# A fused graph-convolution and attention kernel: another order of jobs before the first graph, beside the last one, and between

## The diff under test

- `FIRST` and `SECOND` are plans of their own for iterations -2 and -1; `PLAN` remains for the others and is changed: S2 and H2 of the next graph stand earlier, Q1 stands in pair 4 (was 1), H1 stands whole in pair 15, AX is split over pairs 12 to 14. The two S3 products stand in pair 5, as before.
- The weights are turned and split in iteration -2 for the most part, and the GCN weights one pair earlier.
- Graph 0's x is loaded first, its adjacency in four column blocks with a semaphore each, and AX waits for chunks of x.
- The output has four buffers (was two), the soft-max ring five (was six); the stores of tiles 1 and 2 stand ahead of the second half's query copy.
- In iterations 15 and 16 scores are made ahead of the transposes in each pair, masks are taken ahead of the rest, and for graph 15 VectorE copies two of four transposed tiles (was one).
- The first layer norm follows its products by pair and no longer stands at fixed pairs.

```diff
@@ PLAN
-    0: [(1, H1, 1, 2), (1, H1 + 1, 1, 2)],
-    1: [(0, Q1, 0, 1), (1, S2, 0, 1)],
-    2: [(1, S2 + 1, 0, 1), (1, H2, 0, 2)],
-    3: [(1, H2 + 1, 0, 2), (1, H2, 2, 4)],
-    4: [(1, H2 + 1, 2, 4)],
+    0: [(1, S2, 0, 1)],
+    1: [(1, S2 + 1, 0, 1), (1, H2, 0, 2)],
+    2: [(1, H2 + 1, 0, 2)],
+    3: [(1, H2, 2, 4), (1, H2 + 1, 2, 4)],
+    4: [(0, Q1, 0, 1)],
...
-    12: [(1, K1, 0, 1), (2, ADJ_T + 3, 0, 1)],
-    13: [(2, AX, 0, 4)],
-    14: [(2, AX + 1, 0, 2)],
-    15: [(2, AX + 1, 2, 4), (2, H1, 0, 1), (2, H1 + 1, 0, 1)],
+    12: [(2, AX, 0, 3), (2, ADJ_T + 3, 0, 1)],
+    13: [(1, K1, 0, 1), (2, AX, 3, 4), (2, AX + 1, 0, 2)],
+    14: [(2, AX + 1, 2, 4)],
+    15: [(2, H1, 0, 1), (2, H1 + 1, 0, 1), (2, H1, 1, 2), (2, H1 + 1, 1, 2)],
...
+FIRST = {
+    8: [(2, ADJ_T, 0, 1)],
+    9: [(2, AX, 0, 1), (2, ADJ_T + 1, 0, 1)],
+    10: [(2, AX, 1, 2), (2, ADJ_T + 2, 0, 1)],
+    11: [(2, AX, 2, 3), (2, ADJ_T + 3, 0, 1)],
+    12: [(2, AX, 3, 4), (2, AX + 1, 0, 4)],
+    13: [(2, H1, 0, 1), (2, H1 + 1, 0, 1), (2, H1, 1, 2), (2, H1 + 1, 1, 2)],
+    14: [(2, S2, 0, 1), (2, S2 + 1, 0, 1)],
+    15: [(2, H2, 0, 2), (2, H2 + 1, 0, 2)],
+}
+SECOND = {
+    0: [(1, H2, 2, 4), (1, H2 + 1, 2, 4)],
+    1: [(1, S3, 0, 1), (1, S3 + 1, 0, 1)],
+    2: [(1, OUT3, 0, 1), (1, OUT3 + 1, 0, 1)],
+    3: [(1, OUT3 + 2, 0, 1), (1, OUT3 + 3, 0, 1)],
+    4: [(2, ADJ_T, 0, 1), (2, ADJ_T + 1, 0, 1)],
+    5: [(1, X_T, 0, 1), (1, X_T + 1, 0, 1)],
+    6: [(2, AX, 0, 2)],
+    7: [(1, K0, 0, 1), (1, Q0, 0, 1)],
+    8: [(1, V, 0, 1)],
+    9: [(1, V + 1, 0, 1), (2, ADJ_T + 2, 0, 1)],
+    10: [(1, K1, 0, 1), (2, ADJ_T + 3, 0, 1)],
+    11: [(2, AX, 2, 4)],
+    12: [(2, AX + 1, 0, 2)],
+    13: [(2, AX + 1, 2, 4)],
+    14: [(2, H1, 0, 1), (2, H1 + 1, 0, 1)],
+    15: [(2, H1, 1, 2), (2, H1 + 1, 1, 2)],
+}
...
-QKVO = ((1, (-1, 0), (-1, 1)), (0, (-1, 1), (-1, 3)), (2, (-1, 2), (-1, 4)), (3, (-1, 4), (-1, 5)))
-GCN_AT, ORDER_BIASES_AT, BIASES_AT = (-2, 12), (-2, 12), (-2, 13)
+QKVO = ((1, (-2, 13), (-2, 13)), (0, (-2, 14), (-2, 14)), (2, (-2, 14), (-2, 15)), (3, (-1, 0), (-1, 5)))
+GCN_AT, ORDER_BIASES_AT, BIASES_AT = ((-2, 11), (-2, 12), (-2, 12)), (-2, 11), (-2, 12)
...
-    SOFT = 6
+    SOFT = 5
...
-        out_sb = sb("out_sb", [P, 2, F])
+        out_sb = sb("out_sb", [P, NT, F])
...
+        def by_vector(g, slot):
+
+            return slot % GROUP == 0 or (g == B - 1 and slot % GROUP == 2)
...
@@ sync
-            sp.dma_start(adj_in[:], adj_v[0]).then_inc(adj_loaded, 16)
             sp.dma_start(x_in[:], x_v[0]).then_inc(x_loaded, 16)
+            for t in range(NT):
+                sp.dma_start(adj_in[:, :, t * P:(t + 1) * P], adj_v[0, :, :, t * P:(t + 1) * P])\
+                    .then_inc(first_adj_loaded[t], 16)
...
                 store((b, -1), 0)
                 stack_group(b - 1, 1, "k")
-                stack_group(b - 1, 1, "q")
                 copy_v(b - 1, 1)
                 store((b, -1), 1)
                 store((b, -1), 2)
+                stack_group(b - 1, 1, "q")
                 store((b, -1), 3)
...
@@ tensor, iteration
-                    turn(b, first)
-                    out_product(b, second)
-                    turn(b, second)
-                    context(b, second)
-                    turn_reciprocals(b, second)
-                    scores(b, first)
-                    scores(b, second)
+                    if b >= B - 1:
+
+                        scores(b, first)
+                        turn(b, first)
+                        scores(b, second)
+                        out_product(b, second)
+                        turn(b, second)
+                        context(b, second)
+                        turn_reciprocals(b, second)
+                    else:
...
@@ vector, normalise2
-                if (n := due(graph, 16 * NT // 2, 16 * (t // 2))) is not None:
-                    dve.wait_ge(out_stored[t % 2], n)
+                if (n := due(graph, 16, 0)) is not None:
+                    dve.wait_ge(out_stored[t], n)
@@ vector, iteration
-                    if p in NORM1_PAIRS:
-                        normalise1((b, 1), NORM1_PAIRS.index(p))
...
+                    if outs and outs[-1][1] == NT - 1:
+                        normalise1((b, 1), 0)
+                    if p > 0 and OUT3 + NT - 1 in [j for _, j in jobs_in(b, p - 1)]:
+                        normalise1((b, 1), 1)
```

More of the change, by code:

```diff
@@ L52 @@
     11: [(1, V, 0, 1), (1, V + 1, 0, 1), (2, ADJ_T + 2, 0, 1)],
-    12: [(1, K1, 0, 1), (2, ADJ_T + 3, 0, 1)],
-    13: [(2, AX, 0, 4)],
-    14: [(2, AX + 1, 0, 2)],
-    15: [(2, AX + 1, 2, 4), (2, H1, 0, 1), (2, H1 + 1, 0, 1)],
-}
-FIRST_PAIR = min(p for p in PLAN for off, *_ in PLAN[p] if off == 2)
+    12: [(2, AX, 0, 3), (2, ADJ_T + 3, 0, 1)],
+    13: [(1, K1, 0, 1), (2, AX, 3, 4), (2, AX + 1, 0, 2)],
+    14: [(2, AX + 1, 2, 4)],
+    15: [(2, H1, 0, 1), (2, H1 + 1, 0, 1), (2, H1, 1, 2), (2, H1 + 1, 1, 2)],
+}
+FIRST = {
[26 more added lines that the diff above has]
+}
 RELU_JOBS = (H1, H1 + 1, H2, H2 + 1)
@@ L68 @@
 SPLIT_X_SLOTS, LO_OF_X_SLOTS = (2, 4), (4, 5, 6, 7)
-NORM1_PAIRS = (7, 8)
 RESIDUAL_SLOTS, X_WITH_BIAS_SLOTS = (8, 9, 10, 11), (16, 18, 20, 22)
-QKVO = ((1, (-1, 0), (-1, 1)), (0, (-1, 1), (-1, 3)), (2, (-1, 2), (-1, 4)), (3, (-1, 4), (-1, 5)))
-GCN_AT, ORDER_BIASES_AT, BIASES_AT = (-2, 12), (-2, 12), (-2, 13)
+QKVO = ((1, (-2, 13), (-2, 13)), (0, (-2, 14), (-2, 14)), (2, (-2, 14), (-2, 15)), (3, (-1, 0), (-1, 5)))
+GCN_AT, ORDER_BIASES_AT, BIASES_AT = ((-2, 11), (-2, 12), (-2, 12)), (-2, 11), (-2, 12)
 DRAIN_SLOTS = NORM2_LAG - 3
@@ L92, in gcn_attention_kernel @@
     STACK_DMAS = 2 * TERMS
-    SOFT = 6
-    VECTOR_HEAD, ACT_COPIES = 0, GROUP - 1
+    SOFT = 5
     x_v = x.rearrange("b (t p) f -> b p t f", p=P)
@@ L180, in gcn_attention_kernel @@
         x_loaded, adj_loaded = sem("x_loaded"), sem("adj_loaded")
+        first_adj_loaded = [sem(f"first_adj_loaded{t}") for t in range(NT)]
         mask_loaded = [sem(f"mask_loaded{t}") for t in range(NT)]
@@ L183, in gcn_attention_kernel @@
         v_ready = [sem(f"v_ready{g}") for g in range(GROUPS)]
-        out_stored = [sem(f"out_stored{k}") for k in range(2)]
+        out_stored = [sem(f"out_stored{t}") for t in range(NT)]
         x_hi, x_lo, xb_ready, res_ready = sem("x_hi"), sem("x_lo"), sem("xb_ready"), sem("res_ready")
@@ L227, in pairs @@
             if b == -2:
-                return range(FIRST_PAIR, PAIRS)
+                return range(min(FIRST), PAIRS)
             return range(DRAIN_SLOTS // 2 if b == B else PAIRS)
         def units_in(b, pair):
-            return [((b, off), j, lo, hi) for off, j, lo, hi in PLAN[pair] if b < B and exists((b, off))]
+            plan = {-2: FIRST, -1: SECOND}.get(b, PLAN)
+            return [((b, off), j, lo, hi) for off, j, lo, hi in plan.get(pair, []) if b < B and exists((b, off))]
         def jobs_in(b, pair):
@@ L268, in bank_for @@
             return job_ps[bank_of[b + off, j]]
[L270 to L275, removed]
+        def by_vector(g, slot):
+            return slot % GROUP == 0 or (g == B - 1 and slot % GROUP == 2)
+        vector_copied, scalar_copied = {}, {}
+        for g in range(B):
+            for slot in range(SLOTS):
+                n = g * SLOTS + slot + 1
+                vector_copied[g, slot] = sum(by_vector(*divmod(k, SLOTS)) for k in range(n))
+                scalar_copied[g, slot] = n - vector_copied[g, slot]
         def split_target(j):
@@ L355, in store @@
                     sp.wait_ge(out_ready, n)
-                    sp.dma_start(out_v[b + off, :, t, :], out_sb[:, t % 2, :]).then_inc(out_stored[t % 2], 16)
+                    sp.dma_start(out_v[b + off, :, t, :], out_sb[:, t, :]).then_inc(out_stored[t], 16)
             def iteration(b):
@@ L387, in _ @@
                 iteration(b)
-            for k in range(2):
-                n = due((B - 1, 0), 16 * NT // 2, 16 * NT // 2)
-                sp.wait_ge(out_stored[k], n)
+            for t in range(NT):
+                sp.wait_ge(out_stored[t], 16 * B)
         @block.tensor
@@ L430, in job @@
                     pe.wait_ge(job_done, ended[previous])
-                if j == ADJ_T:
-                    pe.wait_ge(adj_loaded, due(graph, 16, 16))
+                if j < AX and starting(graph):
+                    pe.wait_ge(first_adj_loaded[j], 16)
+                elif j == ADJ_T:
+                    pe.wait_ge(adj_loaded, due(graph, 16, 0))
                 if starting(graph):
@@ L449, in job @@
                 elif j < H1:
-                    if j == AX and lo == 0:
-                        pe.wait_ge(x_hi, due(graph, 2, 2))
-                        pe.wait_ge(x_lo, due(graph, NT, NT))
+                    if j == AX:
+                        pe.wait_ge(x_hi, due(graph, 2, (hi + 1) // 2))
+                        pe.wait_ge(x_lo, due(graph, NT, hi))
                     f = j - AX
@@ L515, in turn @@
                 pe.wait_ge(probs_ready, due(graph, SLOTS, k + 1))
```

(51 more changed lines are left out.)

## What the kernel has to compute

```python
# GCN, per graph
x1 = relu(adj @ (x @ W1) + b1)
x2 = relu(adj @ (x1 @ W2) + b2)
x3 = adj @ (x2 @ W3) + b3
x = layernorm(x + x3)
# attention, 8 heads of 32
q, k, v = (x @ W.T + b for W, b in ((Wq, bq), (Wk, bk), (Wv, bv)))
scores = (q @ k.T) * 32 ** -0.5 * (adj + adj)
ctx = softmax(scores) @ v
x = layernorm(x + ctx @ Wo.T + bo)
```

## The kernel as it stood

| | |
|---|---|
| median of 3 runs | 1214.74 us (1212.23 to 1215.84) |
| profiled execution | 1217.85 us, span 1216.0 us |
| TensorE busy (PE) | 1172.0 us, 96% |
| VectorE busy (DVE) | 922.1 us, 76% |
| ScalarE busy (ACT) | 774.2 us, 64% |
| GpSimd busy (POOL) | 331.7 us, 27% |
| DMA traffic | 129.99 MB, mean 107 GB/s |
| TensorE granted clock, mean | 0.987 of full speed |

### One profiled run, no edit

One profiled execution on the slowest core, in us unless ns is written; L12 is line 12 of the kernel. 1 busy time (PEld: TensorE's weight loads), 2 busy tenths in 40 slices (PEclk: granted clock), 3 DMA queues, 4 the chain that ended last, 5 costly groups with the idle time before them and its releaser, 6 DMA issues.

```text
span 1216.0 us, 29969 instructions
## 1 busy us (share of the span) xinstructions
PE 1172.0 (96%) x10706; PEld 1010.5 (83%) x10706; DVE 922.1 (76%) x2607; ACT 774.2 (64%) x1764; POOL 331.7 (27%) x906
## 2 busy tenths in 40 slices
PE   6779999999999999999999999999999999999987
PEld 5668888888888888888888888888888888888765
DVE  3547778787777878788787877878777787877776
ACT  3136667667576666666666666766757666666665
POOL 4103132231323223132231413223141322312131
PEclk8889999999999999999999999999999999999989
DMA  6093955919376490946729295591938649093760
GB/s 212 1 163 46 177 85 71 184 31 184 55 145 113 62 189 26 189 64 102 155 47 187 38 179 79 76 182 33 186 49 158 99 65 189 23 140 62 111 99 18
DMA packets 91585, 129.99 MB, mean 107 GB/s; under 512 B 7336, under 2 KB 42288, under 8 KB 91440
## 3 DMA queue, kind: packets, MB, share of 16 engines
q1 hardware_dynamic: 91440, 128.09, 59.2%
HBM read 44.18 MB, written 8.39 MB: 43 GB/s over the span
## 4 chain that ended last, share of the span: by engine, by line
PE 89%; DVE 3%; DMA 3%; ACT 2%; issue 1%; SPq 1%; POOL 0%; POOLq 0%; DVEq 0%; ACTq 0%
PE job L403 43%; PE turn L525 17%; PE ctx_ps L550 10%; PE score L508 9%; PE ctx_ps L578 4%; PE ctx_ps L561 3%; PE job L447 2%; DMA q_stack<-q_l 1%; DVE hids_l L845 1%; PE job L480 1%; ACT y L638 1%; DMA out<-out_sb 1%; DVE hids_h L843 1%; SPq L338 1%; DMA x_in<-in_x 1%
## 5 line engine op out<-in xcount | busy, mean ns | idle before, releaser
L626 ACT ACTIVATE probs<-probs,shift 128x512 f32<-128x512 f32 x512 | 365.8, 717 | 66.0 <-POOL shift L954 65.8
L724 DVE CUSTOM_DVE_ANT_0 probs<-score,mask 128x512 f32<-128x512 f32 x512 | 332.4, 687 | 85.7 <-PE score L508 82.8
L954 POOL TENSOR_SCALAR shift<-rowmax 128x1 f32<-128x1 f32 x512 | 109.6, 214 | 710.6 <-DVE rowmax L724 709.3
L525 PE MATMUL turn<-ident,probs 128*128 128x128 f32 x2048 | 280.6, 274 | 8.4 <-ACT probsT L614 7.4
L525 PEld LDWEIGHTS turn<-ident,probs 128*128 128x128 f32 x2048 | 239.2, 141 | 38.4 <-ACT probs L626 11.0
L614 ACT ACTIVATE probsT<-turn 128x512 f32<-128x512 f32 x384 | 226.1, 589 | 64.7 <-PE turn L525 64.7
L508 PE MATMUL score<-k_stack,q_stack 128*128 128x512 f32 x512 | 185.4, 441 | 8.5 <-DMA q_stack<-q_l 6.3
L550 PE MATMUL ctx_ps<-probsT,v_use 128*32 128x128 f32 x4096 | 139.2, 277 | 0.0
L550 PEld LDWEIGHTS ctx_ps<-probsT,v_use 128*32 128x32 f32 x4096 | 104.6, 110 | 21.9 <-issue 21.8
L648 ACT ACTIVATE prod_h<-job 128x512 fp32r<-128x512 f32 x96 | 57.4, 598 | 86.6 <-PE job L403 86.6
L638 ACT ACTIVATE y<-job,b_cols 128x512 f32<-128x512 f32 x64 | 44.0, 687 | 103.6 <-PE job L403 103.6
(11 more groups left out here) (102 smaller groups left out, 2459.8 us busy)
## 6 DMA issues: line engine op xcount, KB each, us to landing
adj_in<-in_adj SPq DMA_DIRECT2D x16, 1024.0 KB, 16.2
mask<-in_adj SPq DMA_DIRECT2D x64, 256.0 KB, 8.7
k_stack<-k_h SPq DMA_DIRECT2D x64, 256.0 KB, 5.6
k_stack<-k_l SPq DMA_DIRECT2D x64, 256.0 KB, 8.1
q_stack<-q_h SPq DMA_DIRECT2D x64, 256.0 KB, 9.7
q_stack<-q_l SPq DMA_DIRECT2D x64, 256.0 KB, 10.9
x_in<-in_x SPq DMA_DIRECT2D x16, 512.0 KB, 14.7
v_use<-v_new SPq DMA_DIRECT2D x32, 256.0 KB, 12.3
```

What stands on the lines that cost most here:

```text
L525: last = pe.transpose(turn_ps[k % 2][:, c * P:(c + 1) * P], probs[:, ring, c * P:(c + 1) * P], ident[:])
L626: act.activation(ring, ring, ACT.Exp, bias=shift[:, k % 8:k % 8 + 1], scale=SCORE_SCALE, accum_out=rowsum[:, step % 2, h:h + 1]).then_inc( ...
L724: dve.tensor_tensor_reduce(probs[:, soft(b, i), :], score_ps[i % 2][:], mask[:, t, :], 1.0, float(np.finfo(np.float32).min), ALU.mult, ALU ...
L954: pool.tensor_scalar(shift[:, h:h + 1], rowmax[:, h:h + 1], -SCORE_SCALE, None, ALU.mult).then_inc(shift_ready, 1)
```

## A guess before measuring

The prediction took TensorE to bound the kernel between the first and last graph, busy 1172.0 of 1216.0 us. It summed 1214.7 less 8 at the start and 10 at the end to about 1197 us, range 1186 to 1210.

## Timing with the edit

The kernel needs nearly the same time, 0.49% more.

The changed kernel takes 1219.27 us (median of 7 runs, 1218.57 to 1224.19), the kernel before 1214.63 us beside it: 1.0049 times as long, with a 95% interval of 1.0029 to 1.007. It is slower by about half a per cent, and outside the predicted range. Its profiled execution took 1224.19 us, with a span of 1222.4 us, the slowest of the seven.

The account below looks back on a forecast made before the run.

Parts of the forecast that it names:

- The start: Before the first score, at 79.6 us in the kernel before: 8 us saved.
- an earlier first product: At the start: with x first and column blocks, the first products can begin about 3 us earlier.
- weight splits out of the chain: At the start: splits that stood inside the chain for 1.5 us move ahead of it.
- keys and queries three pairs earlier: At the start: pair 7 in place of 10, so more of graph 1's work fills the 13.9 us stack copy.
- The end: Beside the last graph: 10 us saved, from the store and the shorter rounds, less the late Q1 copy.
- The store that VectorE waited for: At the end: a gap about 9 us over the usual step goes with four output buffers and earlier stores.
- The new order and the second copy on VectorE: At the end: rounds of score, mask, exponential, copy shorten by some 0.7 us in seven steps, 5 us.
- The late Q1 copy: Last graph: Q1 in pair 4 leaves three pairs of 2.9 us for a copy of about 13 us; costs 4 us.
- The middle: The fourteen middle iterations: arithmetic is unchanged, so they should keep their pace.
- The premise: In the middle, from 300 to 1000 us: TensorE waits only 2.7 us in total.
- The way in which the forecast saw the time end on the slow side: Middle: late Q1 copy misses pair 8, 2 us in each of sixteen iterations; 1238 us with half the savings; slower given 0.04.

## Review

### Why the prediction was wrong

The forecast was 1197 us: 8 us saved before the first score, 10 us beside the last graph, nothing in between. Measured were 1219.27 us, 4.6 us more than before. All three terms were off, two of them in sign.

**The main cause** is that both ends of the kernel became slower, by 7.8 us before the first score and 6.6 us beside the last graph, more than the 9.8 us that the iterations between them gained (read from profiled executions). With the new middle alone on the old kernel the time was 1204.27 us. With only the transposes of graph 0 put ahead of its AX products the changed kernel took 1209.99 us, and with only the old order and copies beside the last graph 1211.11 us: each of the two alone turns the loss into a gain.

**The start, forecast at 8 us saved, was 7.8 us lost.** One step held: x landed first and the first product started 3.0 us sooner (8.54 in place of 11.52 us). The step that failed came next, that an earlier first product is an earlier end of AX. The plan puts product, transpose, product, transpose in one in-order queue, so the transpose of a block waited for the copy and subtraction of the one before, which needed its own transpose. The changed kernel's timeline at the second round, first the product, then the transposes, then the two halves of the split, then the product that waited for them:

```profile
9.52 0.63 PE L439 MATMUL job<-adjT_h,xs_l 128*128 128x512 f32 x1
...
9.95 1.05 PE L485 MATMUL job<-ident,adj_in 128*128 128x128 f32 x4
...
11.04 0.60 ACT L698 ACTIVATE adjT_h<-job 128x512 fp32r<-128x512 f32 x1 [3.38 <-PE job L485]
11.67 0.69 DVE L914 TENSOR_TENSOR adjT_l<-job,adjT_h 128x512 fp32r<-128x512 f32 x1 [3.28 <-ACT adjT_h L698]
...
12.51 0.76 PE L439 MATMUL job<-adjT_h,xs_h 128*128 128x512 f32 x1 [1.50 <-DVE adjT_l L914]
```

Three such rounds take 11.9 us for nine products. They also leave TensorE at the 1.2 GHz level: the next fifteen products take 6.47 us, 0.43 us each. With the transposes first all 24 products take 5.99 us and end 11 us sooner. The forecast had read the landing times and not the order in which the engine would meet the work. The other terms of the start, weight splits out of the chain and keys and queries three pairs earlier, brought nothing together. From the first H1 product to the first score it is 57.4 us with the old start (18.6 to 76.0 us), 57.4 us with the changed start and the transposes first (16.0 to 73.5 us), and 57.4 to 57.6 us in four runs with the changed start; the run with the old start has one stretch of 3.4 us at the low granted clock more in it. So even with its queue mended the start saves 2.5 us and not 8. How the two terms share in this was not tested. Two rows bear on it: the copy that the first score waits for takes 13.85 us in both profiles, whatever work fills it, and VectorE's four instructions on the first hidden layer (30.16 to 34.12 us) took 3.9 us beside GpSimd's work on whole tensors. With the old start they took 2.2 us. These 1.7 us stand against the 1.5 us that the splits had taken in the chain.

**The end, forecast at 10 us saved, was 6.6 us lost.** It had three terms.
- The store that VectorE waited for was sized at 9 us and was worth 3.1. With Q1 early and the old order and copies put back the stretch from the last graph's first score to the end was 58.7 us, with the old end 61.8. The sum took the store's flight of 11.6 us and a gap in the chain of waits for the wait. VectorE itself waited 2.6 us for it; the rest of the flight ran beside work, among it six masks from 1162.5 us on. The kernel before:

```profile
1174.17 0.41 DVE L831 TENSOR_SCALAR out_sb<-y,mv,rstd 128x256 f32<-128x256 f32 x1 [2.59 <-DMA out<-out_sb]
```

- The new order and the second copy on VectorE were to save 5 us and cost 7.1: with both as before the stretch from the last graph's first score to the end falls from 68.4 to 61.3 us. The copies alone are 4.4 us of that, the order 2.7. The forecast of the copies counted the busy time that moves off ScalarE and not VectorE's place in the loop: its copy stands behind the masks of both slots, and the transpose two slots on waits for the bank that the copy frees. TensorE waited for such copies 9.7 us, in six pieces of up to 2.1 us, in place of 6.9 us for ScalarE in pieces of at most 0.7. The order put the last graph's first score, which waits for the stacked queries, ahead of the transposes and products of its pair: TensorE stood 3.5 us there. In the run with the old order it made those instructions in the same gap, from 1145.6 to 1148.6 us, and waited 0.6 us. No run changes this one pair, but the 3 us of work moved out of the wait account for the 2.7 us.
- The late Q1 copy was to cost 4 us and cost 2.6 in these stretches, with either order. Here the mechanism was right: the queries of the second half were issued at 1173.0 us, landed at 1183.2 us, and slot 16 started then.

**The middle, forecast unchanged, gained 9.8 us.** With the new middle alone its iterations 1 to 13 took 71.55 us each, in place of 72.08. The premise was that TensorE waits only 2.7 us there in all. The row behind it, of the waits from 300 to 1000 us, said ten waits of 0.27 us, one for each iteration, always at the same place, and they were set aside as nothing. The start of the S3 product that waited was late by 0.43 us, and one at its side by 0.09, so each iteration gave 0.52 us once Q1 (the projection of the second half's queries) stood between the end of H2 and S3: 6.8 us over graphs 1 to 13. The Trainium skill (Perfetto Trace Analysis, Tensor Engine Instruction) says that TensorE's end times are estimated and not observed; the trace agrees in so far as a gap of 0.55 us between starts, 0.43 us over the usual 0.12, is recorded as 0.27 us of idle time. Another 2.4 us came in iteration 14, of which 0.52 us are the same wait and 1.39 us the six H1 products that moved from its first pair into the iteration before; the rest was not separated. For graph 1 they moved ahead of the first score, where TensorE waits for the stacked queries anyhow.

The way in which the forecast saw the time end on the slow side, the late Q1 copy missing pair 8 in every iteration, did not happen: iterations 1 to 13 repeat at 71.56 us, with no wait of TensorE in any row between 300 and 1000 us.

### What to carry to other kernels

Where an in-order engine interleaves transposes with products that need their result two engines later, put all the transposes first; data that lands earlier gains nothing if the queue behind it is serial, and short bursts with idle time between them also leave TensorE at its lower level. On an engine that is saturated, a wait of 0.27 us that comes at one place in each iteration is worth a look, since nothing hides it: here the new order of jobs between the ends gave 0.7%, most of it from this wait. And to move work to an engine with idle time, look at what stands ahead of it in that engine's queue and who waits for its end, not at its busy share. Work that is put behind a wait for a DMA no longer fills that wait.

### What the runs showed of the hardware

- Before the first clock entry of a trace the pace of the products tells the level. In the changed kernel it is 0.43 us for 512 columns up to 26.2 us, the 1.2 GHz level, and 0.23 us from 27.4 us on, near the 2.4 GHz level; the first entry, 1.00, stands at 26.5 us. In the run with the transposes first the 0.23 us begin at 10.96 us, and the first entry stands at 10.9 us. The 1.00 that the view prints before it is not the level.
- The granted clock varied from run to run at the same instructions. The changed kernel's profile has 0.50 from 35 to 40 us, other runs with the same start have 1.00 there; their first scores came at 88.1 and at 83.4 to 84.2 us. So a start can move by 4 us between executions of the same instructions.
- VectorE's cast and subtraction of the hidden layer took 0.81 and 1.10 us at 30 to 32 us of the changed kernel, and 0.43 and 0.69 us at 46.7 us of it. In the first stretch GpSimd was subtracting weight parts and then adding biases to x:

```profile
30.16 0.81 DVE L893 CAST hids_h<-y 128x512 fp32r<-128x512 f32 x1 [1.80 <-ACT y L688]
30.65 4.04 POOL L1035 TENSOR_TENSOR xb<-x_in,b_rows 128x256 f32<-128x256 f32 x4
31.01 1.10 DVE L895 TENSOR_TENSOR hids_l<-y,hids_h 128x512 fp32r<-128x512 f32 x1
```

The rest of that trace says the same: this subtraction took 1.10 to 1.16 us in the 15 cases in which a GpSimd addition or subtraction of 128x256 or larger tensors ran beside it for more than half of its time, and 0.69 us in the other 49. In the kernel before it took 1.10 us in the one case of this kind and 0.69 us in 63 others. No run moved the GpSimd work away by itself.
